# Four graph layers on one core: the first layer in edge order, with its p rows from slices of a DRAM table

## What was changed

- **Edge order.** No step list. The edges are taken in their order, in two streams of 1564 tiles each, 782 slots of four tiles, 3125 gathers of q rows. The loop has 98 rounds of eight slots, one for each adjacency block (101 before); the last two slots have no edges and build adjacency alone.
- **p rows.** p is no longer kept in SBUF. Its three pieces go to a DRAM table `p_table` (384 bytes a row), chunk by chunk, by SP. For each slot and each of its two streams SP loads the first target's number into a register and fetches the 128 rows from there on (`p_windows`), six slots ahead into eight buffers; `expand0` multiplies the one-hot with them. PE's register load goes.
- **Targets and masks.** `edge_rel` and `edge_mask` are made from one array of all targets (`runs_flagged`, `runs_placed`, `runs_parted`). POOL's 26 fetches for steps go.
- **Last edges.** POOL's 98 `near` gathers go. DVE counts each node's last edge from the group lists, between the loop's rounds 48 and 49 (`ends_from_windows`), with two short products on PE.
- **Order of the preparation.** The windows' gathers start when their places are known; group rows, their turns and codes are put between the q chunks on DVE, PE and ACT. `bad` is read on every engine at the head of the loop, on POOL after its first 32 gathers. It now also tells whether each slot's targets fit into 128 rows; if not, a general loop runs (gathering p rows on POOL), and the step list is made later. SP's load of the carry between the streams stands behind the last adjacency stores.

```diff
+            def p_windows(n, w):
+                _, firsts = nc.values_load_multi_w_load_instructions(
+                    pair_first[:, bass.ds(n * 2, 2)], engines=[sp.engine], min_val=0, max_val=LAST_FIRST,
...
+                if not isinstance(n, int) or n >= DEPTH:
+                    sp.wait_ge(S("l0_pre"), n - (DEPTH - 1))
+                for h in range(2):
+                    sp.dma_start(L0E["win"][:, w, h, :], p_table[bass.ds(firsts[h], PART), :]).then_inc(S(f"l0_win{w}"), 16)
...
-            def expand0(n, s, got):
+            def expand0(n, s, i):
                 pe.wait_ge(S("l0_ohT"), n + 1)
+                pe.wait_ge(S(f"l0_win{s}"), i * 32 + 32)
...
                         ins = mm(ps[:, 0, k * D:(k + 1) * D], L0E["ohT"][:, s % 2, k * PART:(k + 1) * PART],
-                                 p_split[:, bass.ds(got[k], 1), piece, :].rearrange("p o f -> p (o f)"),
-                                 start=piece == 0, stop=piece == 2)
+                                 L0E["win"][:, s, k // 2, piece * D:(piece + 1) * D], start=piece == 0, stop=piece == 2)
...
+            def runs_placed():
+                vec.tensor_tensor(MP["rel"].rearrange("p (n e) -> p n e", e=PAIRS_E), runs,
+                                  MP["first_f"][:, :].unsqueeze(2).to_broadcast([PART, RUN_PAIRS, PAIRS_E]), ALU.subtract).then_inc(S("runs_made"), 1)
+
+            def runs_parted():
+                link(vec.tensor_tensor(GRP["mask"], GRP["runs"][:, 0:RUN], GRP["runs"][:, 1:], ALU.not_equal))
+                vec.tensor_scalar(GRP["mask"], GRP["mask"], -2.0 * BIG, BIG, ALU.mult, ALU.add).then_inc(S("runs_made"), 1)
...
+            for c in range(CHUNKS):
+                q_chunk(c, c % 2)
+                if c:
+                    group_turns(c - 1)
...
+            for c in range(CHUNKS):
+                if c + 1 < CHUNKS:
+                    q_ahead(c + 1, (c + 1) % 2)
+                p_pieces(c, c % 2)
+                if c < GROUP_BATCHES:
+                    group_rows(c)
...
             for b in range(2):
                 pool.wait_ge(S(f"q_stored{b}"), 16 * (CHUNKS // 2))
-            gathers0()
...
+                pool.wait_ge(S(f"p_stored{b}"), 16 * (CHUNKS // 2))
+            for s in range(DEPTH):
+                rows_of(0, s)
+            bad = bad_groups(pool)
+            with pool.If(bad == 0):
+                with pool.Fori(1, ROUNDS - 1) as b:
+                    for s in range(DEPTH):
+                        rows_of(b, s)
...
+            def ends_from_windows():
...
+                for j in range(GROUP):
+                    link(vec.tensor_scalar(GRP["below"], GRP["pair_codes"], j + 0.5, None, ALU.is_lt))
+                    link(vec.tensor_reduce(GRP["at_most"][:, j, :], GRP["below"], AX, ALU.add))
+                    link(vec.scalar_tensor_tensor(GRP["at_most"][:, j, :], GRP["win_i"][:, :], float(GRAINS), GRP["at_most"][:, j, :], ALU.mult, ALU.add))
+                dve.sem_inc(S("ends_counted"), 1)
+                dve.wait_ge(S("ends_turned"), 1)
...
+                rows_placed(GRP["last"][:, :])
```

More of the change, by code:

```diff
@@ new lines, in code_bufs @@
+            words = codes[:, :].bitcast(I32)
+            return dict(hot=codes[:, 0:GROUPS], low=codes[:, GROUPS:2 * GROUPS],
+                        runs=words[:, 0:RUN + 1], mask=codes[:, 2 * (RUN + 1):2 * (RUN + 1) + RUN].bitcast(BF16),
+                        dst_all=words[:, 0:EVEN_COLS],
+                        near_i=a("near_i", [PART, BLOCKS], I32), bad=a("bad", [PART, REAL_CHUNKS]), sum=a("bad_sum", [PART, 1]),
+                        late=a("late", [PART, 1]), wide=a("wide", [PART, WIDE_SLOTS + 1]), done=a("done_rows", [HALF_B - 1, 1], I32), after=a("after", [PART, 1]),
@@ L523, in slot_ahead @@
                 m = b * DEPTH + (place - SCAN_LAG)
-                if s % 2 and (not isinstance(m, int) or 0 <= m < ITERS * SLOTS):
+                if s % 2 and (not isinstance(m, int) or 0 <= m < slots):
                     store_scan(m, b * (DEPTH // 2) + (place - SCAN_LAG) // 2, (place - SCAN_LAG) // 2 % 2)
-            for s in range(DEPTH):
-                slot_ahead(0, s, False)
-            with sp.Fori(1, ADJ_BLOCKS - 1) as b:
-                for s in range(DEPTH):
-                    slot_ahead(b, s)
@@ L689, in near_early, with rows_of @@
[L689 to L692 removed]
+            def rows_of(b, s, count=SLOT):
+                pool.wait_ge(S("l0_idx"), b * DEPTH + (s + 1))
+                if not isinstance(b, int):
+                    pool.sem_inc(S("pool_begun"), 1)
+                for k in range(count):
+                    nc.gpsimd.indirect_dma_start(
+                        out=rows0[:, s, k, :], out_offset=None, in_=q_table,
+                        in_offset=bass.IndirectOffsetOnAxis(idx[:, s, k:k + 1], 0)).then_inc(S(f"l0_rows{s}"), 16)
@@ L1352, in _ @@
-            hot0(0, -1)
-            for s in range(DEPTH):
-                slot0(0, s)
-            with dve.Fori(1, ADJ_BLOCKS - 1) as b:
-                for s in range(DEPTH):
-                    slot0(b, s)
-            dve.wait_ge(S("l0_idx"), (ADJ_BLOCKS - 2) * DEPTH + 1)
-            near, test, last = GRP["near"][:, 0:BLOCKS, :], GRP["test"], GRP["last"][:, :]
-            ids = GRP["id"][:, :].unsqueeze(2).to_broadcast([PART, BLOCKS, GRAINS])
-            link(vec.tensor_tensor(test, near, ids, ALU.is_le))
@@ new lines, in _ @@
+            chain[0] = chain[1]
+            with dve.Else():
+                for s in range(DEPTH):
+                    slot_p(0, s)
+                with dve.Fori(1, ROUNDS) as b:
+                    for s in range(DEPTH):
+                        slot_p(b, s)
+                scan0(ROUNDS * DEPTH - 1, DEPTH - 1, ROUNDS - 1)
+                dve.wait_ge(S("near_got"), 16 * BLOCKS)
+                ends_from_grains()
+                dve.sem_inc(S("dve_chain"), looped - chain[0])
+            chain[0] = looped
@@ L1958, in expand0 @@
-            def expand0(n, s, got):
+            for c in range(CHUNKS):
+                q_chunk(c, c % 2)
+                if c:
+                    group_turns(c - 1)
+            pe.wait_ge(S("bad_counted"), earlier("bad_counted") + 1)
+            pe.wait_ge(S("l0_piece"), 4 * CHUNKS)
+            pe.wait_ge(S("q_staged"), CHUNKS)
+            pe.sem_inc(S("pe_begun"), 1)
+            mm(ps[0:1, 0, 511:512], GRP["sum"][:, :], ones_col, start=True, stop=True).then_inc(S("bad_total"), 1)
+            pe.wait_ge(S("group_done"), GROUP_BATCHES)
@@ L2035, in sums @@
+            with pe.Else():
+                for s in range(DEPTH):
+                    slot_p(0, s)
+                with pe.Fori(1, ROUNDS) as b:
+                    for s in range(DEPTH):
+                        slot_p(b, s)
+                last = ROUNDS * DEPTH - 1
+                msg0(last, last % SLOTS)
+                for m in (last - 1, last):
+                    turn0(m, m % 2, last + 1)
             def sums(layer, width):
```

986 lines of the change are left out of this document (553 added, 433 removed), and 2 rows, old and new, of the table OTHER_BRANCH.

## The program it belongs to

```python
h = jnp.maximum(_layernorm(x), 0.0)
# layer 0: for each edge, then the maximum over the edges of a target node
x_i, x_j = h[dst], h[src]
e = jax.nn.relu(jnp.concatenate([x_i, x_j - x_i], -1) @ W1 + b1) @ W2 + b2
x = x + where(isfinite(m := segment_max(e, dst, 12500)), m, 0)
# layer 1: two mean aggregations over the edges, with dense products
# layer 2: per edge relu([h[src], edge_attr] @ W1 + b1) @ W2 + b2, mean over dst, two dense products
# layer 3: segment_sum(h[src], dst)
```

## Baseline

| | us |
|---|---|
| median of three runs | 10334.47 (10333.95 to 10334.79) |
| span of the profiled execution | 10329.1 |
| preparation, until the first gather of the loop | 257.5 |
| loop of layer 0, first to last gather | 257.5 to 4364.4 |
| gathers of last rows (L737) | 4385.5 to 4512.7 |
| layer 1, adjacency products | 4525 to 6257 |
| layers 2 and 3 | 6257 to 10329 |

### Its profile

How to read it: one execution, slowest core, us unless ns; L and a number is a source line. 1 busy time by engine, 2 the same in 40 slices (tenths; PEclk the granted TensorE clock), 3 DMA queues, 4 the chain that set the end, 5 groups by cost and what they waited for, 6 DMA issues and landing times.

```text
span 10329.1 us, 225917 instructions
## 1 busy us (share of the span) xinstructions
PE 8512.8 (82%) x64328; PEld 7207.4 (70%) x64329; DVE 6373.7 (62%) x13543; ACT 2717.0 (26%) x6304; POOL 6322.1 (61%) x6640
## 2 busy tenths in 40 slices
PE   4777777777777877769999998888888888888888
PEld 3555555555555555559999997777777777777777
DVE  7888888888888888841112213455555555555556
ACT  1444444444444444400010001111111111111110
POOL 5777777777777777630000005777777777777773
PEclk6777878788888787879999996578778787888788
DMA  3455555555555555569989993245555555555557
GB/s 86 151 166 172 167 164 169 171 165 168 176 167 179 167 177 168 163 244 355 355 339 377 378 378 131 66 135 147 145 147 147 147 148 144 148 147 146 144 148 233
DMA packets 916694, 1942.48 MB, mean 188 GB/s; under 512 B 204802, under 2 KB 604640, under 8 KB 865762
## 3 DMA queue, kind: packets, MB, share of 16 engines
q1 hardware_dynamic: 676304, 1603.67, 44.6%
q0 software_dynamic: 213392, 325.18, 13.4%
q10 hardware_dynamic: 26626, 9.63, 0.4%
HBM read 1493.04 MB, written 444.79 MB: 188 GB/s over the span
## 4 chain that ended last, share of the span: by engine, by line
POOL 47%; issue 24%; PE 20%; DMA 5%; DVE 4%; POOLq 1%; ACT 1%; DVEq 0%; ACTq 0%; SPq 0%
POOL rows L685 27%; POOL rows L745 18%; PE ps L2089 15%; DMA rows<-r_table,idx 4%; PE ps L2230 1%; POOL big L737 1%; DVE act L1565 1%; DMA rows<-q_table,idx 1%; POOL near_got L681 0%; PE ps L1913 0%; DVE big L1146 0%; PE ps L1964 0%; PE ps L2076 0%; DMA ring<-adjacency 0%; DVE oh L1203 0%
## 5 line engine op out<-in xcount | busy, mean ns | idle before, releaser
L685 POOL DMA_INDIRECT rows<-q_table,idx x3232 | 3057.7, 946 | 985.1 <-issue 975.3
L745 POOL DMA_INDIRECT rows<-r_table,idx x3128 | 2963.1, 947 | 961.0 <-issue 914.4
L834 ACT CAST xh<-ps 128x784 f32 (+1 forms) x1616 | 1339.2, 829 | 1417.4 <-PE ps L2006 1388.7
L2208 PE MATMUL ps<-act,oh 128*128 128x128 f32 x6256 | 1208.6, 353 | 596.8 <-DVE big L1665 564.6
L2089 PE MATMUL ps<-big,ring 128*128 128x195 bf16 (+1 forms) x18620 | 1636.8, 247 | 10.8 <-DMA ring<-adjacency 10.4
L2089 PEld LDWEIGHTS ps<-big,ring 128*128 128x128 bf16 x18620 | 1603.5, 98 | 20.5 <-DMA ring<-adjacency 10.6
L2208 PEld LDWEIGHTS ps<-act,oh 128*128 128x128 f32 x6256 | 1021.2, 248 | 744.7 <-DVE big L1665 660.0
L1565 DVE TENSOR_TENSOR act<-ps,rows 128x512 f32<-128x512 f32 x782 | 540.5, 691 | 1505.9 <-DMA rows<-r_table,idx 1325.4
L1324 DVE TENSOR_TENSOR oh_hot<-ps,codes 128x1568 bf16<-128x1568 f32 x809 | 1425.4, 1762 | 0.0
L912 ACT ACTIVATE act<-act 128x512 f32<-128x512 f32 x782 | 492.3, 630 | 3311.9 <-DVE act L1565 3311.9
L1964 PE MATMUL ps<-big,ohT 128*128 x9708 | 1288.9, 214 | 5.2 <-DVE ohT L1300 5.1
(11 more groups left out here) (313 smaller groups left out, 8008.2 us busy)
## 6 DMA issues: line engine op xcount, KB each, us to landing
ring<-adjacency SPq DMA_DIRECT2D x196, 1792.0 KB, 7.7
big<-adjacency SPq DMA_DIRECT2D x626, 448.0 KB, 7.7
ring<-adjacency SPq DMA_DIRECT2D x196, 1344.0 KB, 7.9
adjacency<-xh SPq DMA_DIRECT2D x202, 896.0 KB
adjacency<-xh SPq DMA_DIRECT2D x202, 672.0 KB
rel_row<-step_rel SPq DMA_DIRECT2D x405, 256.0 KB
scan_table<-big SPq DMA_DIRECT2D x404, 256.0 KB
rows<-q_table,idx POOLq DMA_INDIRECT x3232
```

The lines of the kernel that those rows point to most:

```text
L685: nc.gpsimd.indirect_dma_start(out=rows0[:, s, k, :], out_offset=None, in_=q_table, in_offset=bass.IndirectOffsetOnAxis(idx[:, s, k:k + 1] ...
L745: nc.gpsimd.indirect_dma_start(out=rows[:, s, k, :], out_offset=None, in_=r_table, in_offset=bass.IndirectOffsetOnAxis(idx[:, s, k:k + 1], ...
L834: nc.scalar.copy(adj_out[:, bass.ds(b % 2, 1), :, at:at + HALF_G * GROUP].rearrange("p o h (g j) -> p g (o h) j", j=GROUP), built[:, :, 0: ...
L2208: ins = mm(ps[:, 4 + s % 2, 0:HID], L2E["oh"][:, s, k, :], L2E["act"][:, s, k, :], start=k == 0, stop=k == SLOT - 1)
```

## Expected

POOL's gathers at 1.251 us each were taken as the bound; preparation -35.8, gathers removed -198.9, POOL's extras +5.5 and drain -5 sum to -234.2, from 10334.5 to 10100 us, with eight in ten for 10070 to 10160.

## Measured

Faster: a run takes 2.4% less time than it did.

The changed kernel takes 10081.34 us (median; 10079.03 to 10084.24) where the kernel before takes 10334.63: a ratio of 0.9755 [0.9741, 0.9769], faster. The forecast was 10100, in a range of 10070 to 10160. The profiled execution of after has a span of 10082.3 us, 246.8 less than the earlier trace rows; the forecast in the same measure was 234.2 less.

| | before | after | difference | forecast |
|---|---|---|---|---|
| start to first gather of the loop (of q rows or near) | 257.5 | 204.0 | -53.4 | -35.8 |
| first to last gather of the loop | 4106.9 | 3907.3 | -199.6 | -193.4 |
| last gather to first gather of last rows | 21.2 | 22.0 | +0.9 | -5 |
| from there to the end | 5943.6 | 5948.9 | +5.3 | 0 |

A forecast was written before the change was run, and what follows sets the result against it.

The forecast's parts named there:

- What bounds the kernel: First-layer loop: POOL's gathers set the pace, 1.251 us each from start to start, with DVE behind POOL.
- Gathers removed: Loop: 3125 q gathers instead of 3232 and 52 near gathers gone, 159 x 1.251 = 198.9 us less.
- POOL's extras, +5.5: Loop: a branch after POOL's 32nd gather, 1.5 us, and gathers delayed by DVE's last-edge count, +4; range 0 to +20.
- The branch, 1.5 in the sum: POOL after its 32nd gather: a register load and a jump, estimated at 1.5 us.
- Preparation, -35.8: Before the first q gather: POOL starts at 221.7 instead of 257.49 us, paid in full; bounds -49 to -22.
- the chunks get longer: Preparation on PE: each q chunk carries a 1.97 us batch of group turns, so chunks follow at 7.96 us.
- The rival that preparation gives nothing: Preparation: window gathers delayed by centring's long operations hold up the rest; POOL starts at 257, total 10136; chance 0.10.
- Drain, -5: After the loop's last gather: DVE's last join follows sooner, so last rows come 5 us earlier; range 0 to -8.
- 10.3 + 4.7 = 15.0: Drain: 10.3 us from last join to last rows, as before, plus 4.7 for a landing and two short last slots.
- Windows at nothing, and SP's slot of 3.1 to 3.9: Loop: SP's p window fetches cost nothing, since its slot of 3.1 to 3.9 us stays under 5.0.
- the rival said of a slot over 5.0: Loop: held DMA issues make SP the bound from 5.0 us a slot; at 5.8 us +626, total 10726; chance 0.03.
- The stages behind, at nothing: Later stages: untouched by the change, as long as before, 0 us; the first layer's gain is carried to the end.

The follow-up runs named there:

- the added 96: Changed kernel with one more, unused gather on POOL in each of rounds 1 to 96; 10205.05 us, ratio 0.9871 to the kernel before.
- the experiments on the drain: Changed kernel with POOL's wait behind the jump, last turns before the empty slots' products, x reloaded on ACT's queue: 10080.07 us; later variants 10081.16 and 10068.41.
- the run with both edits: Changed kernel with eight group batches behind the chunks, plus the drain edits with x's reload at the end of ACT's last slot; 10081.16 us, ratio 0.9752.

## Looking back

### Why the prediction was right, and where it was not

- **What bounds the kernel**: right. POOL's gathers, 1.2507 us each; the added 96 cost what they should.
- **Gathers removed**: right, 159 x 1.251 = 198.9 against 199.6 for the whole loop.
- **POOL's extras, +5.5**: 2.9 (2.52 + 2.25 - 2 x 0.94). The compare took 1.78 us (2.2 taken from the bf16 row), and each held one gather. The Trainium skill, "SBUF — State Buffer", section "Who interferes with whom", has this: a tensor_scalar in a two-port mode holds GpSimd, a reduce on this chip never. The trace agrees, 2.52 and 2.25 beside compares and 0.95 beside reduces. The branch, 1.5 in the sum, does not show: the gather behind it starts 1.24 us after the one before. The long gathers of before, such as that of 2.05, went as well.
- **Preparation, -35.8**: right in sign, mis-sized by 17.6, and beyond its own bounds (-49 to -22). PE started at 101.63 (104.5 forecast; 2.9 us). The step that failed is "the chunks get longer: each now carries a batch of group turns ..., so 7.96". A chunk at the slower speed takes 7.55, since turns overlap the products' ends, and the first of 13 steps has no turns: 5.81 + 12 x 7.55 = 96.4 instead of 103.5, 7.1 us. And in six chunks the products ran nearly twice as fast, down to 89.5 (101.63 to 191.14), 6.9 us; the sum has no term for that, and it was luck of the execution how many there were. The end of the stage (12.9 instead of 13.7, with p stores landing in 2.6 instead of 4.0) gave the last 0.8. The rows that the sum was read from were all at the slower speed; the trace of before had the other one, too, in the batch of turns of 1.09 us at 241.93, but in none of its chunks.
- **The rival that preparation gives nothing**: its mechanism was seen, two gathers of 6.69 and 6.42, 11.2 us more than two of 0.95; but DVE waited for no window, as the argument against it said: the 16th gather began at 98.87, the first group rows at 110.88.
- **Drain, -5**: wrong, +0.9. The last join did come sooner after the last gather (5.3 us instead of 10.9). But the step of "10.3 + 4.7 = 15.0" took the 10.3 from that join to the last rows over from before, and it is 16.7 now (4116.68 to 4133.36). Two slots without edges stand between, and POOL has code to jump over: 3.3 and 3.6 us (4.40 less 0.79), by the experiments on the drain, where both are undone and the stage is 15.1 us (the run with both edits).
- **Windows at nothing, and SP's slot of 3.1 to 3.9**: right, 3.25; without them no faster, doubled no slower, tripled slower, as the rival said of a slot over 5.0.
- **The stages behind, at nothing**: +5.3, of which layers 2 and 3 hold 4.4 (3919.6 instead of 3915.2 from the first to the last gather of L813). The code there is the same. In the thirteen traces of the changed kernel and its variants this stretch is 3917.5 to 3922.4, each time longer than in the one trace of before; no experiment was made on it, and the cause stays open.

In the sum, -17.6 of preparation and -6.2 of the loop stand against +5.9 and +5.3: 12.6 us more gained than forecast. That it came so near owes something to luck, since errors of 24 and 11 us pulled opposite ways; but 199 of the 247 us are gathers that were counted, and that part has its experiment.

### What to carry to other kernels

Where one engine issues at a fixed price without waiting, count its instructions: what is taken off it is gained in full, and work given to another queue is free until that queue's slot reaches the bound's, here 3.25 of 5.0 us, which doubling and tripling it finds. When a loop's last iterations change, read the drain anew, instruction by instruction, with what stands between the last useful work and the store; a distance taken over from before holds only for the order of before. And a reload moved forward to shorten a chain needs its place among the transfers: too early it delayed a store by 5 us, too late it came 20 us after it was wanted (in the one trace of that run), and with one wait that ordered the queues the gain was left.

### What the runs showed of the hardware that was not expected

- From the end of its wait to the next gather POOL took 4.40 us with a jump over the general loop's code in between, and 0.79 with the jump ahead of the wait: 3.6 us hide under a wait that has to be made anyhow. Why the jump costs that much is not shown.
- The 14 products of a chunk ran at 3.36 or at 1.83 us, in other chunks in each execution. The granted clock told the levels apart from the first rise on (0.52 from 150 to 175 us) and stood at 1.00 beside slow products ahead of it. With it the first gather moved by 4.5 us (199.55 and 204.04) between executions of one kernel.
- A gather beside DVE's long subtraction, square or compare ended 0.81 or 0.82 us after it in all four cases of the changed kernel, whenever it had begun; so each held one gather, for what was left of the operation.
